# The edge attention stage of a graph network kernel: table loads on SyncE, predicated carry, head piece fetched at the end, reciprocal roots on VectorE

## The chip, the cores and the metric

The kernel runs on one core of a Trainium2 chip, in float32. The metric is the device time of one execution in microseconds. The kernel before was timed three times.

## The reference: what is computed

A graph has N = 100000 nodes with 128 features and E = 50000 edges, sorted by destination. First a two-layer graph attention network with four heads runs on the normalised and clipped features and is added to them. Then comes an edge attention block with a feed-forward network. The change touches the attention of that block. With `h` the layer-normalised rows it computes, cut to what matters:

```python
Q, K, V = h @ WQ.T, h @ WK.T, h @ WV.T
s = concat([deg[dst] - deg[src], coords[dst] - coords[src]])
xi = relu(Q[dst] + K[src] + s @ WS.T)
logits = xi @ w_a
alpha = exp(logits - max over the edges of dst) / (their sum + 1e-9)
v_mix = V[src] + xi @ WE.T
z = zeros(N, 128).at[dst].add(alpha[:, None] * v_mix)
z = z * (1 + sigmoid(deg[:, None] * w_g + b_g))
```

The rows that enter are normalised twice: once in front of the block (and clipped at zero), once as its first step. Each normalisation needs a reciprocal root of a variance per row.

## The kernel before

The kernel is written engine by engine: each engine has its own instruction queue, and semaphores order them. It runs through stages one after another: set-up (weights turned, edge tables built), a first pass over all nodes, attention layer 1, attention layer 2, the edge stage (`edge_attention`), a feed-forward pass over all nodes, and a last scaling pass.

In the edge stage the 50000 edges lie as 125 partitions of 400 consecutive edges. One step takes B = 4 edges of each partition, so there are NB = 100 steps. Since edges are sorted by destination, a segment of edges with one destination is a run within a partition (or crosses into the next). The softmax is a running one: a maximum and a weighted sum are carried from edge to edge, and when a segment ends its row is scattered to the table `tab_z`. Segments that cross partitions are joined after the last step from the state at each partition's end and from `F`, the state where the partition's first segment ends (its head piece).

The helper `run_steps` turns a list of pairs (lag, stage function) into a software pipeline: in turn n an engine runs, in the order of the list, each stage for step n - lag. So the list is the order of work on that engine, and the lag says how many turns a stage stands behind. `need` and `wait_ge` are waits on semaphores, `Chain.put` raises a semaphore after an instruction and `Chain.sync` waits until all put so far are done, so that an instruction may read what the one before it wrote. `stand_alone` raises a semaphore in an instruction of its own, and that instruction bears the waits in front of it.

What a step does, by engine and line:

- SyncE loads the old destination rows into `DR` (line 736), one DMA a step.
- GpSimd copies the step's source indices (line 747) and keep flags (749) out of tables that lie whole in SBUF, issues four indirect gathers of source rows into `XX` (750 and 751, by the helper at line 233), copies the scatter indices (767) and three flags (769), computes two reciprocal roots by a power of -0.5 (`rsqrt2`, line 762, and `rsqrt1`, line 758), each on 8 values per partition, and issues four indirect scatters of finished rows (776).
- ScalarE masks the old rows by the keep flag (`mask`, line 220), subtracts means (855), scales (862), moves transposed rows out of PSUM (832, 833), clips (838), takes the gate's tanh (849) and the exponentials (844), and weighs the values (877 to 880).
- TensorE transposes rows (792, 794), projects them (802 to 807), and computes values and logits (817 to 819).
- VectorE runs, in this order: `scale` (940 to 944), `take` (means and variances: eight line 917 and the helper `moments`, lines 85 to 95), `centre` (the same after clipping: 927, 929, lines 85 to 97), `carry` (destination rows: an edge that continues a segment takes the row of the edge before, line 228 four times, and line 907), `args` (running maximum, lines 959 to 967) and `main` (running sums: line 978 per edge, and after each one line 980, which adds the state to `F` where the head piece ends; then the division and the gate, 712 to 718).

The order of the stages on each engine is the list given to `run_steps`:

```python
run_steps(pool, NB, [(0, fetch), (7, flags), (3, rsqrt2), (1, rsqrt1), (10, write_rows)], DEEP)
run_steps(v, NB, [(4, scale), (1, take), (3, centre), (0, carry), (8, args), (9, main)], DEEP)
```

Attention layer 2, which stands before the edge stage and isn't changed, also gathers four rows and scatters four per step on GpSimd (lines 233 and 434); its tables, old rows and states are loaded and stored by SyncE (lines 357 to 391).

Of the kernel before, what the change touches and what calls it, by code (L numbers as in the profile page):

```python
# [19 lines left out]
P = 128  # L20
# [618 lines left out]
def edge_attention(nc, k):  # L639
# [5 lines left out]
    T, NB, N = k.T, k.NB, k.N  # L645
# [6 lines left out]
    K_MAIN = 2 * B + 4  # L652
    W = k.W
    used = []
    with ExitStack() as ctx, ExitStack() as blocks:
# [3 lines left out]
        def sem(name):  # L659
            if name.rstrip("0123") in k.by_pool_dma:  # L660
# [3 lines left out]

        IB = sb("IB", [EP, SLOTS, B], I32)
        OB = sb("OB", [EP, SLOTS, B], I32)
        FB = sb("FB", [EP, SLOTS, B, 3])
        KF = sb("KF", [EP, SLOTS, B, 2])
        DR = sb("DR", [EP, SLOTS, B, P])
# [5 lines left out]
        vpe, mu, vu, r1, rr = (sb(n, [EP, DEEP, R]) for n in ("vpe", "mu", "vu", "r1", "rr"))  # L675
# [6 lines left out]
        GE = sb("GE", [EP, SLOTS, B, P])  # L682
# [7 lines left out]
        ST = sb("ST", [EP, SLOTS, B, HS])  # L690
# [6 lines left out]
        gat = [sem(f"gat{s}") for s in range(SLOTS)]  # L697
        dr_in = [sem(f"dr_in{s}") for s in range(SLOTS)]
        keep_in, carry_steps, masked, weighed = (sem(n) for n in ("keep_in", "carry_steps", "masked", "weighed"))
        K_CARRY = 1 + B  # L700
        rows_from = k.dst_rows[1].rearrange("(p t) f -> p t f", t=T)
        rows_out = [sem(f"rows_out{s}") for s in range(SLOTS)]
        (idx_in, flags_in, r1_in, r2_in, tr_done, hT_ready, mm_done, xi_ready, v_done, exp_done,
         take_steps, centre_steps, scale_steps, args_steps, main_steps, init, join_out, gj_arg, gj_exp, passed, u_ready, h_ready, gate_done, gate_ready) = (
            sem(n) for n in ("idx_in", "flags_in", "r1_in", "r2_in", "tr_done", "hT_ready", "mm_done", "xi_ready", "v_done",
                             "exp_done", "take_steps", "centre_steps", "scale_steps", "args_steps", "main_steps", "init", "join_out",
                             "gj_arg", "gj_exp", "passed", "u_ready", "h_ready", "gate_done", "gate_ready"))
        k.join_ps = (pS, pD)

        def finish(v, c, acc, n, out, dn, ge):  # L710

            c.put(v.tensor_scalar(dn, acc[:, :, C], 1e-9, 2.0, ALU.add, ALU.mult))
            c.sync()
            c.put(v.reciprocal(dn, dn))
            c.sync()
            c.put(v.tensor_tensor(out, acc[:, :, 0:C], dn.unsqueeze(2).to_broadcast([EP, n, C]), ALU.mult))
            c.sync()
            c.put(v.scalar_tensor_tensor(out, ge, 3.0, out, ALU.add, ALU.mult))

        def join_finish(v, c, acc, n, out):  # L720
# [8 lines left out]
            nc, k, "e_", H, C, ST[:, (NB - 1) % SLOTS, B - 1].unsqueeze(1), F[:, :].unsqueeze(1), ctx, sem, (main_steps, NB * K_MAIN), None, join_finish)  # L729
# [3 lines left out]
        def _(sp):  # L733
            def load_rows(st):
                need(sp, carry_steps, (st.m - 3) * K_CARRY)
                sp.dma_start(DR[:, st.slot], rows_from[:, bass.ds(st.m * B, B), :]).then_inc(dr_in[st.slot], 16)

            run_steps(sp, NB, [(0, load_rows)], DEEP)

        @block.gpsimd  # L740
        def _(pool):
            last_row = pool.to_reg(N - 1)

            def fetch(st):
# [11 lines left out]
            def rsqrt1(st):  # L756
                pool.wait_ge(take_steps, (st.m + 1) * K_TAKE)
                pool.tensor_tensor(r1[:, st.wslot], vpe[:, st.wslot], k.half[0:EP, 0:R], ALU.pow).then_inc(r1_in, 1)

            def rsqrt2(st):  # L760
                pool.wait_ge(centre_steps, (st.m + 1) * K_CENTRE)
                pool.tensor_tensor(rr[:, st.wslot], vu[:, st.wslot], k.half[0:EP, 0:R], ALU.pow).then_inc(r2_in, 1)

            def flags(st):
                s = st.slot
                need(pool, rows_out[s], 16 * B * st.k)
                pool.tensor_copy(OB[:, s], k.idx[:, bass.ds(st.m * B, B), 4])
                need(pool, main_steps, (st.m - 3) * K_MAIN)
                pool.tensor_copy(FB[:, s], k.flag[:, bass.ds(st.m * B, B), 2:5]).then_inc(flags_in, 1)

            def write_rows(st):
                pool.wait_ge(flags_in, st.m + 1)
# [6 lines left out]
            run_steps(pool, NB, [(0, fetch), (7, flags), (3, rsqrt2), (1, rsqrt1), (10, write_rows)], DEEP)  # L779
# [5 lines left out]
        def _(pe):  # L785
            def turn(st):
                s = st.slot
# [34 lines left out]
            run_steps(pe, NB, [(8, values), (6, turn), (7, project)], DEEP)  # L822
# [3 lines left out]
        def _(act):  # L826
# [19 lines left out]
            def gate(st):  # L846
                act.wait_ge(gate_done, st.m + 1)
                need(act, main_steps, (st.m - 3) * K_MAIN)
                act.activation(GE[:, st.slot], pG[0:EP, :].rearrange("p (t f) -> p t f", t=B), ACT.Tanh, scale=0.5).then_inc(gate_ready, 1)

# [7 lines left out]
            def scale_rows(st):  # L858

                act.wait_ge(scale_steps, (st.m + 1) * K_SCALE)  # L860
                for i in range(R):
                    last = act.activation(XX[:, st.wslot, i], XX[:, st.wslot, i], ACT.Identity, bias=nmr[:, st.wslot, i:i + 1],
                                          scale=rr[:, st.wslot, i:i + 1])
                last.then_inc(h_ready, 1)

            def mask(st):
                act.wait_ge(dr_in[st.slot], 16 * (st.k + 1))
# [902 lines left out]
```

## Time and profile before

| | |
|---|---|
| median of three runs | 7781.83 us (7778.04 to 7789.61) |
| profiled execution, its own time | 7783.45 us |
| span of the profiled execution | 7781.7 us |
| busy in the span | TensorE 76%, VectorE 72%, GpSimd 62%, ScalarE 38% |
| edge stage | from about 4036 to 5767 us of the span |

The span runs from the first to the last instruction of one execution taken by the hardware profiler. Busy time is that of instructions with work; waits, register and branch instructions don't count. An engine can be busy and not set the time, so the waits have to be read with it. For indirect DMAs the busy time of GpSimd is the time in which it writes their descriptors; the data move later, on the DMA engines.

### The profile page before, as it was taken

How to read it: one execution, taken by the hardware profiler on the slowest of the kernel's cores; microseconds unless marked ns; L12 is line 12 of the kernel's file. 1: busy time of each engine (PE TensorE's matmuls, PEld its weight loads, DVE VectorE, ACT ScalarE, POOL GpSimd, SP SyncE). 2: the span in 40 equal slices, each digit the busy share in tenths (PEclk: the TensorE clock that was granted, in tenths of full speed). 3: DMA queues.
4: the chain of work that ended last, by engine and by line, in shares of the span. 5: the costliest groups of instructions: out<-in, count | busy, mean ns of one | idle time of the engine just before them, and what ended most of it. 6: DMA issues, size and time to landing. Idle time of an engine off the chain costs nothing. (4 is left out here: it accounts for less than half of the span.)

```text
span 7781.7 us, 121119 instructions
## 1 busy us (share of the span) xinstructions
PE 5945.9 (76%) x25323; PEld 4250.5 (55%) x25323; DVE 5608.8 (72%) x22445; ACT 2972.3 (38%) x6784; POOL 4863.4 (62%) x4223
## 2 busy tenths in 40 slices
PE   6999777777777599989946676666669999999900
PEld 3555566666666577777735555555544444444400
DVE  7998344444444487777857777777779999999876
ACT  4666111111111132222216666666655554455400
POOL 2222788888888688888868888888854444444400
PEclk9999666666666677777766667667679999999955
DMA  7999444444444344444431111111112222222299
GB/s 259 365 363 355 117 121 120 119 122 121 120 121 120 102 119 118 117 117 117 117 84 44 42 41 42 41 41 43 38 51 97 97 97 94 96 97 97 82 396 396
DMA packets 842688, 1020.77 MB, mean 131 GB/s; under 512 B 302166, under 2 KB 470641, under 8 KB 842340
## 3 DMA queue, kind: packets, MB, share of 16 engines
q1 hardware_dynamic: 569636, 780.66, 29.4%
q0 software_dynamic: 244480, 185.48, 9.9%
q10 hardware_dynamic: 28224, 51.39, 1.7%
q14 instruction: 301, 2.47, 0.1%
q8 instruction: 47, 0.77, 0.0%
HBM read 466.18 MB, written 571.55 MB: 133 GB/s over the span
## 5 line engine op out<-in xcount | busy, mean ns | idle before, releaser
L578 DVE TENSOR_TENSOR g_MH<-g_MH 125x4 f32<-125x4 f32 x200 | 33.2, 166 | 940.9 <-PE g_pL L499 926.3
L1130 PE MATMUL f_pH<-f_hT,F1T 128*128 128x512 f32 x1568 | 706.5, 593 | 0.0
L1136 PE MATMUL f_pF<-f_GT,F2T 128*128 128x512 f32 x1568 | 705.3, 592 | 0.0
L1051 POOL TENSOR_TENSOR f_r<-f_vu,half 128x4 f32<-128x4 f32 x196 | 199.6, 1018 | 792.1 <-DVE f_vu L95 792.1
L817 PE MATMUL e_pV<-WVT,e_hT 128*125 128x128 f32 x800 | 301.5, 479 | 514.0 <-ACT e_xiT L838 512.7
L233 POOL DMA_INDIRECT e_XX<-tab_x,e_IB x400 | 515.9, 1290 | 179.8 <-issue 169.2
L233 POOL DMA_INDIRECT g_XS<-tab_h,g_IB x400 | 540.8, 1352 | 124.0 <-issue 104.0
L233 POOL DMA_INDIRECT g_XS<-tab_xx,g_IB x400 | 517.2, 1293 | 124.2 <-issue 123.3
L233 POOL DMA_INDIRECT g_XD<-tab_xx,g_IB x400 | 514.7, 1287 | 122.0 <-issue 122.0
L525 ACT ACTIVATE g_ST<-g_MH 125x16 f32<-125x16 f32 x200 | 46.5, 233 | 1415.9 <-DVE g_A L591 1415.9
L434 POOL DMA_INDIRECT tab_h<-g_O,g_OB x400 | 499.3, 1248 | 125.8 <-issue 99.6
L1163 ACT ACTIVATE f_GT<-f_pH,fb 128x512 f32<-128x512 f32 x784 | 539.0, 687 | 100.6 <-PE f_pH L1130 98.3
L434 POOL DMA_INDIRECT tab_x<-g_O,g_OB x400 | 493.1, 1233 | 131.7 <-issue 130.2
L467 PE MATMUL g_pTs<-ident,g_XS 125*128 125x125 f32 x800 | 150.0, 319 | 548.6 <-DMA g_XD<-tab_xx,g_IB 441.9
L776 POOL DMA_INDIRECT tab_z<-e_O,e_OB x400 | 488.0, 1220 | 115.3 <-issue 114.7
L1635 POOL TENSOR_TENSOR rstd<-vpe,half 128x4 f32<-128x4 f32 x196 | 205.2, 1047 | 551.1 <-DVE vpe L95 551.1
L817 PEld LDWEIGHTS e_pV<-WVT,e_hT 128*125 128x125 f32 x800 | 206.3, 317 | 532.1 <-issue 469.7
L467 PEld LDWEIGHTS g_pTs<-ident,g_XS 125*128 125x128 f32 x800 | 101.3, 160 | 696.6 <-DMA g_XD<-tab_xx,g_IB 505.0
L1130 PEld LDWEIGHTS f_pH<-f_hT,F1T 128*128 128x128 f32 x1568 | 283.3, 191 | 282.4 <-issue 282.4
L1136 PEld LDWEIGHTS f_pF<-f_GT,F2T 128*128 128x128 f32 x1568 | 282.7, 190 | 281.7 <-issue 281.7
L499 PE MATMUL g_pL<-g_bent_att,g_lr 128*125 128x4 f32 x1600 | 386.2, 312 | 0.0
L498 PE MATMUL g_pL<-g_bent_att,g_lr 128*125 128x4 f32 x1600 | 381.9, 309 | 0.0
(422 smaller groups left out, 18532.4 us busy)
## 6 DMA issues: line engine op xcount, KB each, us to landing
tab_xx<-X SPq DMA_DIRECT2D x196, 512.0 KB, 4.6
tab_st<-g_ST SPq DMA_DIRECT2D x200, 265.6 KB
tab_z<-g_zero SPq DMA_DIRECT2D x100, 512.0 KB, 6.1
X<-in_x SPq DMA_DIRECT2D x196, 256.0 KB, 4.5
tab_h<-H1N SPq DMA_DIRECT2D x196, 256.0 KB, 4.5
tab_x<-X SPq DMA_DIRECT2D x196, 256.0 KB, 4.7
f_X<-tab_x SPq DMA_DIRECT2D x196, 256.0 KB
f_Z<-tab_z SPq DMA_DIRECT2D x196, 256.0 KB
```

What stands on the lines that cost most here:

```text
L233: return pool.indirect_dma_start(to, None, table, bass.IndirectOffsetOnAxis(index, 0), bounds_check=last_row, oob_is_err=False)
L434: pool.indirect_dma_start(out_t, bass.IndirectOffsetOnAxis(OB[:, st.slot, t:t + 1], 0), O[:, st.slot, t], None, bounds_check=last_row, oob ...
L467: last = nc.tensor.transpose(to[:, t * EP:(t + 1) * EP], rows[:, s, t], k.ident[0:EP, 0:EP])
L498: nc.tensor.matmul(pL[p][0:EP, at:at + H], lr[:, p, 0, edges], bent_att[:, :], start=False, stop=False)
L499: last = nc.tensor.matmul(pL[p][0:EP, at + H:at + 2 * H], lr[:, p, 1, edges], bent_att[:, :], start=False, stop=True)
L776: pool.indirect_dma_start(k.z_t[0:N, :], bass.IndirectOffsetOnAxis(OB[:, st.slot, t:t + 1], 0), O[:, st.slot, t], None, bounds_check=last_ ...
L817: nc.tensor.matmul(pV[p][0:EP, t * P:(t + 1) * P], hT[:, st.slot, 0, t * EP:(t + 1) * EP], W["WVT"][:, :], start=True, stop=False)
L1051: pool.tensor_tensor(r2[:, st.slot], vu[:, st.slot], k.half[:, 0:J], ALU.pow).then_inc(r2_in, 1)
L1130: nc.tensor.matmul(pH[c][:, :], k.F1T[:, c], hT[:, st.slot % 2], start=True, stop=True).then_inc(up_done, 1)
L1136: last = nc.tensor.matmul(pF[:, :], k.F2T[:, c], GT[:, st.slot % 2, c], start=c == 0, stop=c == 3)
L1163: act.activation(GT[:, st.slot % 2, c], pH[c][:, :], ACT.Gelu, bias=k.fb1[:, c:c + 1]).then_inc(gelu_ready, 1)
L1635: pool.tensor_tensor(rstd[:, st.slot], vpe[:, st.slot], half[:, 0:J], ALU.pow).then_inc(rstd_ready, 1)
```

## The change

The edge stage is rewritten in these points:

- The source indices, the scatter indices, the flag that starts a segment (as an offset of -1e30 to the running maximum) and the flag "inside a segment" come from tables in HBM by SyncE, one small DMA each per step, in place of GpSimd's copies. The set-up stores two more tables for that and no longer builds the two that lay whole in SBUF.
- The old destination rows are loaded straight into `XX`. ScalarE's mask goes; VectorE's carry becomes four `copy_predicated`, which overwrite a row with the one before it where the edge is inside a segment.
- The two powers on GpSimd become a stage `roots` on VectorE: both variances lie side by side in `V` (16 values per partition), a first guess is made on the bits as integers, and three Newton steps of three instructions each follow.
- The four sums into `F` per step go. SyncE stores the state of each step to a table, and after the last step GpSimd gathers the head piece from it.
- Some copies on VectorE become maxima of a tensor with itself, and one `tensor_scalar` becomes a `scalar_tensor_tensor`. The order and lags of the stages change on all engines.

```diff
@@ edge_attention: constants @@
-    K_MAIN = 2 * B + 4
+    K_MAIN = B + 4
+    K_CARRY = 1 + B
+    K_ROOT = 10
...
-            c.put(v.tensor_scalar(dn, acc[:, :, C], 1e-9, 2.0, ALU.add, ALU.mult))
+            den_in = acc[:, :, C]
+            c.put(v.scalar_tensor_tensor(dn, den_in, 2e-9, den_in, ALU.add, ALU.add))
@@ sync @@
-            def load_rows(st):
-                need(sp, carry_steps, (st.m - 3) * K_CARRY)
-                sp.dma_start(DR[:, st.slot], rows_from[:, bass.ds(st.m * B, B), :]).then_inc(dr_in[st.slot], 16)
-            run_steps(sp, NB, [(0, load_rows)], DEEP)
+            def load_index(st):
+                need(sp, gat[st.slot], 16 * B * st.k)
+                stand_alone(sp, loads_passed)
+                sp.dma_start(IB[:, st.slot], in_rows[:, steps(st), 0]).then_inc(idx_in[st.slot], 16)
+            def load_old(st):
+                need(sp, tr_done, st.m - 7)
+                stand_alone(sp, loads_passed)
+                sp.dma_start(XX[:, st.wslot, B:R], rows_from[:, steps(st), :]).then_inc(old_in[st.wslot], 16)
...
+            def store_state(st):
+                sp.wait_ge(main_steps, (st.m + 1) * K_MAIN)
+                stand_alone(sp, loads_passed)
+                sp.dma_start(st_rows[:, steps(st), :], ST[:, st.wslot]).then_inc(st_out[st.wslot], 16)
+            run_steps(sp, NB, [(0, load_index), (2, load_old), (2, load_inner), (9, load_offset), (12, load_out), (14, store_state)], DEEP)
@@ gpsimd @@
             def fetch(st):
                 s = st.slot
-                need(pool, gat[s], 16 * B * st.k)
-                pool.tensor_copy(IB[:, s], k.idx[:, bass.ds(st.m * B, B), 0]).then_inc(idx_in, 1)
-                need(pool, carry_steps, (st.m - 3) * K_CARRY)
-                pool.tensor_copy(KF[:, s], k.flag[:, bass.ds(st.m * B, B), 0:2]).then_inc(keep_in, 1)
-                pool.wait_ge(idx_in, st.m + 1)
+                pool.wait_ge(idx_in[s], 16 * (st.k + 1))
...
-            def rsqrt1(st):
-            def rsqrt2(st):
-            def flags(st):
...
-            run_steps(pool, NB, [(0, fetch), (7, flags), (3, rsqrt2), (1, rsqrt1), (10, write_rows)], DEEP)
+            run_steps(pool, NB, [(0, fetch), (11, write_rows)], DEEP)
+            for s in range(DEEP):
+                pool.wait_ge(st_out[s], 16 * ((NB - 1 - s) // DEEP + 1))
+            pool.wait_ge(head_clear, 1)
+            gather(pool, F[:, :], k.se_t, k.idxE[:, 0:1], pool.to_reg(E - 1)).then_inc(head_in, 16)
@@ tensor @@
-            run_steps(pe, NB, [(8, values), (6, turn), (7, project)], DEEP)
+            run_steps(pe, NB, [(6, turn), (7, project), (8, values)], DEEP)
@@ scalar @@
-            run_steps(act, NB, [(0, mask), (5, scale_rows), (2, centre_rows), (6, affine_rows), (7, relu_xi), (7, gate), (8, exps), (8, weigh)], DEEP)
+            run_steps(act, NB, [(2, centre_rows), (5, scale_rows), (6, affine_rows), (9, exps), (7, relu_xi), (7, gate), (9, weigh)], DEEP)
@@ vector @@
             def carry(st):
-                carry_rows(v, c, lambda t: XX[:, st.wslot, B + t], DR[:, s], KF[:, s],
-                           [(t, XX[:, st.wslot, B + t - 1] if t else back_row[:, :]) for t in range(B)])
-                c.put(v.tensor_copy(back_row[:, :], XX[:, st.wslot, R - 1]))
+                for t in range(B):
+                    stand_alone(v, carry_passed)
+                    c.put(v.copy_predicated(XX[:, st.wslot, B + t], KB[:, s, t:t + 1].to_broadcast([EP, P]),
+                                            XX[:, st.wslot, B + t - 1] if t else back_row[:, :]))
+                    c.sync()
+                c.put(v.tensor_tensor(back_row[:, :], XX[:, st.wslot, R - 1], XX[:, st.wslot, R - 1], ALU.max))
...
+            def roots(st):
+                v.wait_ge(centre_steps, (st.m + 1) * K_CENTRE)
+                need(v, root_steps, st.m * K_ROOT)
+                c = cr.at(st.m * K_ROOT)
+                x = V[:, st.wslot].rearrange("p a r -> p (a r)")
+                c.put(v.tensor_scalar(YI[:, :], x.bitcast(I32), -0.5, 1597463007.0, ALU.mult, ALU.add))
+                c.sync()
+                y = YI[:, :].bitcast(F32)
+                for i, to in enumerate((YA[:, :], YA[:, :], Y[:, st.wslot])):
+                    c.put(v.scalar_tensor_tensor(YT[:, :], y, -0.5, y, ALU.mult, ALU.mult))
+                    c.sync()
+                    c.put(v.tensor_tensor(YT[:, :], YT[:, :], x, ALU.mult))
+                    c.sync()
+                    c.put(v.scalar_tensor_tensor(to, YT[:, :], 1.5, y, ALU.add, ALU.mult))
+                    c.sync()
+                    y = to
...
-                    c.put(v.scalar_tensor_tensor(F[:, :], ST[:, s, t], FB[:, s, t, 2:3], F[:, :], ALU.mult, ALU.add))
...
-            run_steps(v, NB, [(4, scale), (1, take), (3, centre), (0, carry), (8, args), (9, main)], DEEP)
+            run_steps(v, NB, [(9, args), (1, carry), (1, take), (3, centre), (4, roots), (4, scale), (10, main)], DEEP)
@@ build: set-up and first pass @@
+                sp.dma_start(offset_t.rearrange("(p t) f -> p t f", t=T), offset_sb[:, :, :]).then_inc(tables_out, 16)
+                sp.dma_start(inner_t.rearrange("(p t) f -> p t f", t=T), inner_sb[:, :, :]).then_inc(tables_out, 16)
```

## Rows read from the trace of the kernel before

**Rows 1.** The page's first line: span of the profiled execution.

```profile
span 7781.7 us, 121119 instructions
```

**Rows 2.** Windows, mid edge stage: PE, PEld, DVE, ACT, POOL busy (instructions), clock, DMA, GB/s.

```profile
4400.00:4600.00 200.00, 140.52 (x588) 111.70 (x589) 154.84 (x702) 124.18 (x367) 165.39 (x165) 0.62 0.16 41
```

**Rows 3.** Waits, 4300 to 5500 us: total us, times, longest.

```profile
ACT e_DR L220 <- POOL e_KF L749: 429.7, 70, 6.3
...
PE e_pV L817 <- ACT e_xiT L838: 396.2, 70, 7.1
DVE e_XX L228 <- ACT e_DR L220: 178.7, 70, 2.9
...
DVE e_g L940 <- POOL e_r L758: 17.1, 7, 2.5
POOL e_XX L233 <- PE e_pX L794: 4.5, 5, 0.9
```

**Rows 4.** Groups by line and shape, GpSimd, 4300 to 5500 us: count, busy us, mean ns.

```profile
L233 POOL DMA_INDIRECT e_XX<-tab_x,e_IB x280 | 361.2, 1290 | 126.5 <-issue 122.0 <-PE e_pX L794 4.5
L776 POOL DMA_INDIRECT tab_z<-e_O,e_OB x280 | 340.8, 1217 | 79.5 <-issue 79.5
L758 POOL TENSOR_TENSOR e_r<-e_vpe,half 125x8 f32<-125x8 f32 x70 | 123.1, 1758 | 0.0
...
L769 POOL COPY e_FB<-flag 125x12 f32 x66 | 13.8, 209 | 0.0
```

**Rows 5.** Timeline of GpSimd, attention layer 2: start, length in us; first gathers of two turns.

```profile
3206.37 1.34 POOL L233 DMA_INDIRECT g_XS<-tab_h,g_IB  x1 [0.30 <-DVE g_prod L609]
...
3219.20 1.39 POOL L233 DMA_INDIRECT g_XS<-tab_h,g_IB  x1 [0.30 <-issue]
```

**Rows 6.** Groups by line and shape, VectorE, 4300 to 5500 us.

```profile
L907 DVE COPY e_back_row<-e_XX 125x128 f32<-125x128 f32 x70 | 15.8, 226 | 2.4
```

**Rows 7.** Timeline of VectorE, from one turn of the edge stage.

```profile
4500.83 0.35 DVE L978 SCALAR_TENSOR_TENSOR e_ST<-e_ST,e_XE,e_Wt 125x129 f32<-125x129 f32 x1
4501.22 0.35 DVE L980 SCALAR_TENSOR_TENSOR e_F<-e_ST,e_FB,e_F 125x130 f32<-125x130 f32 x1
4501.49 0.35 DVE L978 SCALAR_TENSOR_TENSOR e_ST<-e_ST,e_XE,e_Wt 125x129 f32<-125x129 f32 x1
...
4509.93 0.17 DVE L85 TENSOR_TENSOR e_tmpm<-e_bn 125x8 f32<-125x8 f32 x1
4510.02 0.17 DVE L86 TENSOR_TENSOR e_tmpm<-e_bn 125x8 f32<-125x8 f32 x1
...
4510.61 0.17 DVE L92 SCALAR_TENSOR_TENSOR e_tmpm<-e_tmpm 125x8 f32<-125x8 f32 x1
4510.81 0.47 DVE L95 TENSOR_SCALAR e_vpe<-e_tmpm 125x8 f32<-125x8 f32 x1
...
4515.06 1.13 DVE L228 SCALAR_TENSOR_TENSOR e_XX<-e_XX,e_KF,e_DR 125x128 f32<-125x128 f32 x3
```

**Rows 8.** Line 89 over the whole span: ns min/median/max, first and last start.

```profile
L89 DVE TENSOR_SCALAR f_mean<-f_tmpm x196: 169/170/172, 5775.6 to 7359.7; 128x4 f32<-128x4 f32 x196
...
L89 DVE TENSOR_SCALAR e_mu<-e_tmpu x100: 171/547/624, 4066.8 to 5697.3; 125x8 f32<-125x8 f32 x100
```

**Rows 9.** Lines 718 and 188, VectorE: ns min/median/max, first and last start.

```profile
L718 DVE SCALAR_TENSOR_TENSOR e_O<-e_GE,e_O x100: 691/692/694, 4138.1 to 5750.1; 125x512 f32<-125x512 f32 x100
...
L188 DVE TENSOR_TENSOR e_j_total<-e_j_f x1: 294/294/294, 5756.3 to 5756.3; 125x129 f32<-125x129 f32 x1
```

**Rows 10.** Timeline of SyncE, one turn of layer 2: first and last of seven issues.

```profile
3206.05 0.28 SPq L357 DMA_DIRECT2D g_IB<-tab_in  x1
...
3209.40 0.41 SPq L391 DMA_DIRECT2D tab_st<-g_ST  x1
```

**Rows 11.** DMA issues, the edge stage's gathers: count, median us to landing.

```profile
e_XX<-tab_x,e_IB POOLq DMA_INDIRECT x400, 3.6
```

**Rows 12.** Timeline of GpSimd at the end of the edge stage: its last scatter.

```profile
5762.60 1.19 POOL L776 DMA_INDIRECT tab_z<-e_O,e_OB  x1 [0.30 <-issue]
```

More of the change, by code:

```diff
@@ L663, in sem, with ring @@
             return used[-1]
+        def ring(name, n=SLOTS):
+            return [sem(f"{name}{s}") for s in range(n)]
         IB = sb("IB", [EP, SLOTS, B], I32)
         OB = sb("OB", [EP, SLOTS, B], I32)
-        FB = sb("FB", [EP, SLOTS, B, 3])
-        KF = sb("KF", [EP, SLOTS, B, 2])
-        DR = sb("DR", [EP, SLOTS, B, P])
+        NB_ = sb("start_offset", [EP, SLOTS, B])
+        KB = sb("inner", [EP, SLOTS, B], I32)
         back_row = sb("back_row", [EP, P])
@@ L674, in edge_attention @@
         bnu, tmpu = sb("bnu", [EP, R, 6]), sb("tmpu", [EP, 3, R])
-        vpe, mu, vu, r1, rr = (sb(n, [EP, DEEP, R]) for n in ("vpe", "mu", "vu", "r1", "rr"))
+        V = sb("V", [EP, DEEP, 2, R])
+        mu = sb("mu", [EP, DEEP, R])
+        Y = sb("Y", [EP, DEEP, 2 * R])
+        YI = sb("YI", [EP, 2 * R], I32)
+        YA, YT = sb("YA", [EP, 2 * R]), sb("YT", [EP, 2 * R])
         eps2 = sb("eps2", [EP, R])
@@ L696, in edge_attention @@
         pV = [ctx.enter_context(nc.psum_tensor(f"e_pV{i}", [P, 512], F32)) for i in range(2)]
[L697 to L700, printed above, removed]
-        rows_from = k.dst_rows[1].rearrange("(p t) f -> p t f", t=T)
[L702 to L707, printed above, removed]
+        gat, rows_out = ring("gat"), ring("rows_out")
@@ L708, in edge_attention, with steps @@
+        rows_from = k.dst_rows[1].rearrange("(p t) f -> p t f", t=T)
+        st_rows = k.se_t.rearrange("(p t) f -> p t f", t=T)
+        in_rows, out_rows, offset_rows, inner_rows = (x.rearrange("(p t) f -> p t f", t=T) for x in (k.in_t[1], k.out_t[0], k.offset_t, k.inner_t))
         k.join_ps = (pS, pD)
+        def steps(st):
+            return bass.ds(st.m * B, B)
         def finish(v, c, acc, n, out, dn, ge):
-            c.put(v.tensor_scalar(dn, acc[:, :, C], 1e-9, 2.0, ALU.add, ALU.mult))
+            den_in = acc[:, :, C]
+            c.put(v.scalar_tensor_tensor(dn, den_in, 2e-9, den_in, ALU.add, ALU.add))
@@ L847, in gate @@
                 act.wait_ge(gate_done, st.m + 1)
-                need(act, main_steps, (st.m - 3) * K_MAIN)
-                act.activation(GE[:, st.slot], pG[0:EP, :].rearrange("p (t f) -> p t f", t=B), ACT.Tanh, scale=0.5).then_inc(gate_ready, 1)
+                need(act, main_steps, (st.m - 7) * K_MAIN)
+                act.activation(GE[:, st.wslot], pG[0:EP, :].rearrange("p (t f) -> p t f", t=B), ACT.Tanh, scale=0.5).then_inc(gate_ready, 1)
             def centre_rows(st):
@@ L970, in main @@
             def main(st):
-                s, prev, p = st.slot, (st.slot - 1) % SLOTS, st.slot % 2
+                s, w, prev, p = st.slot, st.wslot, (st.wslot - 1) % DEEP, st.slot % 2
                 v.wait_ge(weighed, st.m + 1)
@@ L1538, in _ @@
                 c.sync()
-                c.put(v.tensor_tensor(idx[:, :, 4], tmp[:, :], now, ALU.add))
                 c.put(v.tensor_tensor(out_sb[0][:, :, 0], tmp[:, :], now, ALU.add))
@@ L1729, in build @@
         k.EA, k.ET, k.F1T, k.F2T, k.N, k.NB, k.NBm, k.NG, k.NT, k.S1T = EA, ET, F1T, F2T, N, NB, NBm, NG, NT, S1T
-        k.S2T, k.T, k.W, k.WS6, k.ZR, k.a, k.col, k.fb1, k.flag, k.gsum = S2T, T, W, WS6, ZR, a, col, fb1, flag, gsum
-        k.half, k.ident, k.idx, k.idxP, k.ones, k.row, k.rows_of, k.seb1, k.srow, k.tail_ones = half, ident, idx, idxP, ones, row, rows_of, seb1, srow, tail_ones
+        k.S2T, k.T, k.W, k.WS6, k.ZR, k.a, k.col, k.fb1, k.gsum = S2T, T, W, WS6, ZR, a, col, fb1, gsum
+        k.half, k.ident, k.idxP, k.ones, k.row, k.rows_of, k.seb1, k.srow, k.tail_ones = half, ident, idxP, ones, row, rows_of, seb1, srow, tail_ones
         k.WG6 = WG6
```

113 lines of the change are left out of this document (59 added, 54 removed).

## Prediction

> **What bounds the kernel now.** The profiled execution took 7783.45 us, of which the span is 7781.7 us [rows 1]; the median of the three runs shown, 7781.83 us, lies 1.6 us below it. I sum against the profiled execution.
>
> The change lies in the edge stage. I first read the table of windows, to see which engine is full there: in a stretch from the middle of the stage GpSimd is busy 165 of 200 us, VectorE 155, TensorE 141, ScalarE 124 [rows 2]. Shares do not settle it, so next come the waits of a stretch of 1200 us, in which 70 turns run, 17.14 us each [rows 3]. GpSimd waits for others 4.5 us in all. ScalarE waits 429.7 us for the copy of the keep flags that GpSimd makes (line 749), VectorE in turn 178.7 us for the rows that ScalarE masks with them, and 17.1 us for GpSimd's roots. So everybody waits, directly or by one step, for GpSimd's queue.
>
> The groups of GpSimd say what fills it [rows 4]: per turn four gathers at 1.29 us, four scatters at 1.22, two powers at 1.76 and four small copies at about 0.2 (of either one stands). That is 10.0 + 3.5 + 0.8 = 14.3 us, and with the 0.3 us that stands before each of eight indirect DMAs 16.7; the last 0.4 goes to steps between. The queue is full: GpSimd sets the turn.
>
> **The change part by part.** *GpSimd.* The powers and copies go, 4.3 us a turn, and only eight indirect DMAs stay. The second attention layer shows that queue in this very form: four gathers and four scatters repeat after 3219.20 - 3206.37 = 12.83 us [rows 5]. So GpSimd could turn in 12.8 us, and the next engine in line decides.
>
> *VectorE now.* In the 70 turns it waits for others 178.7 + 17.1 = 195.8 us, 2.8 per turn [rows 3]. The rest, 17.1 - 2.8 = 14.3 us, is its own chain, the small gaps between dependent steps included. From there I count what changes.
>
> *F sums go.* Four instructions of line 980. They do not cost their 0.35 us: from one line 978 to the next it is 0.66 us with line 980 between [rows 7], and a dependent chain of like instructions without anything between, line 228, steps by (1.13 - 0.35) / 2 = 0.39 us. So 4 x 0.27 = 1.1 us go.
>
> *Roots come.* Ten dependent instructions on 16 elements. Dependent small ones are 0.20 us apart (line 92 to line 95), independent ones 0.09 (lines 85, 86) [rows 7]. All ten here depend on the one before, so 2.0 us, and 0.2 for the longer tile and for the first one, of which more below: 2.2. Lower end 2.0; upper end 2.9, with 0.24 for a step and a stall of 0.45.
>
> *Carry.* Four predicated copies take the place of four multiply-adds of 0.35 us. The trace has no such copy. The nearest rows: the plain copy of the same size, 0.23 us [rows 6], below; two passes of a two-input instruction, 0.70, above; I take 0.35, since it too streams two inputs of 128 elements. Before each stands a semaphore step that bears the wait; I give it 0.03 (0 to 0.05). The copy that ends the chain, 0.226 us, becomes a two-input maximum, which took 0.294 at nearly that size [rows 9]. The chain was 4 x 0.39 + 0.23 = 1.79 us and becomes 4 x (0.35 + 0.04 + 0.03) + 0.29 = 1.97: +0.2 us; the ends are -0.4 and +1.7.
>
> *Sum.* 14.3 - 1.1 + 2.2 + 0.2 = 15.6 us; the replaced copies of one to four elements and the reordered scale step change it by hundredths. I take 15.55. VectorE, not GpSimd, is then late, and GpSimd should wait some 2.5 us a turn for its scatter rows.
>
> *Shared port.* Lines 89 are small one-input scalings. In the feed-forward pass, where GpSimd issues no indirect DMA, they take 0.17 us, in the edge stage 0.55 in the median and 0.62 at most, the twin alike [rows 8]. So VectorE loses 0.37 us twice a turn while GpSimd writes out an indirect DMA. The first root step is of that kind too. I leave the 0.74 as it is and allow 0.1 for the third, because line 95, a like instruction, met a DMA for only 0.3 us in one turn [rows 7] and the phase between the engines will move.
> On this the Trainium skill (SBUF — State Buffer, "Who interferes with whom") says that a one-input instruction in its two-port mode and GpSimd lock each other out of a shared pair of ports, and that the later one waits out the other's whole instruction. The trace agrees that there is a lock; that it lasts a whole DMA no row here shows. By that rule the sum would be the one of the third rival.
>
> *ScalarE and TensorE.* ScalarE loses four masking instructions, and its other groups keep their waits a turn or more ahead of VectorE, so I count nothing; it was 62% busy [rows 2]. TensorE idles 396.2 / 70 = 5.7 us a turn at its first wait alone [rows 3], so its work is 11.5 us at a mean granted clock of 0.62 [rows 2]; were all of it done at the lower level, 0.5, it would be 14.3 us, still under 15.55. Its new order asks for nothing of the same turn but the logits' buffer, which VectorE's first stage frees.
>
> *SyncE.* Six issues a turn in place of one. In the second layer it issues seven within 3.8 us (3206.05 to 3209.40 and 0.41 more) and then waits [rows 10], in a turn of 12.8 us. Each load may run three turns ahead. Cost nothing; without that cover a landing would be added, 3.6 us by that of a gather [rows 11].
>
> *Once only.* One more lag: fill turns stay near 10 us (VectorE's four first stages instead of GpSimd's gathers and powers), and there is one more, +8. The head piece: GpSimd gathers it behind its last scatter, a slot of 1.6 us [rows 4], then its landing; the join, which ran hidden beside the last scatters (the last starts at 5762.6, the last output was computed at 5750.8) [rows 9, 12], comes after: +5, between 2 and 10. The set-up loses some copies and gains two stores: 0, give or take 3.
>
> *Total.* From first to last output 99 turns pass in 1612.0 us [rows 9]; at 17.14 they would be 1697, so the last ones, with empty stages, are short. I count 88 full turns: 88 x (17.14 - 15.55) = 140 us saved; less 8 and 5 leaves 127. 7783.45 - 127 = 7656 us, and 7655 beside the median.
>
> **The rivals.** *A new wait* (0.12). The hand-over between TensorE, ScalarE and VectorE (values before logits, logits before values) or a late load takes up half of the gain. For it: TensorE's long wait is on ScalarE, and the orders of three engines change at once. Against it: each stage asks for results of the turn before. Turn 16.35: 88 x 0.8 = 70, less 13: 7726 us.
>
> *The predicated copy runs in two passes* (0.07). For it: no row shows its speed. Against it: every 128-element instruction here is done in 0.23 to 0.35 us. Carry then costs 4 x (0.70 + 0.04 + 0.05) + 0.29 = 3.45 us, 1.66 more than now where I counted 0.2, so the turn is 17.0 and the single costs remain: about 7785 us, no change.
>
> *The lock is long* (0.07, the slower side). Place: the three one-input steps per turn (lines 89 twice, first root step). If each waits out a whole indirect DMA, 1.25 us, the turn is 15.55 - 0.74 - 0.1 + 3.75 = 18.45 us, and 88 x 1.3 + 13 = 128 us are lost: about 7910 us. It decides from the point where the three wait for 2.3 us together, against 0.74 for two now. Against it: no line 89 in the stage took over 0.62 us [rows 8].
>
> *More gain* (0.08). The stalls at lines 89 go as the phase moves and the predicated copy costs like a plain one: 15.55 - 0.84 - 0.6 = 14.1 us, 88 x 3.04 - 13 = 254: about 7530 us.
>
> **How the numbers follow.** My forecast has 0.66. Its own range, by the bounds of roots, carry and stalls taken by halves, is a turn of 14.8 to 16.4, 7590 to 7735 us. The rival of the new wait lies inside; the range I give is 7585 to 7745 and leaves out most of the two slow rivals and of the fast one. About 0.2%, 16 us, is what a measurement of this kernel can tell from no change. Faster: 0.66 + 0.11 + 0.08 = 0.85; the two-pass copy and scraps of others make 0.07 same; the long lock and a part of the two-pass case 0.08 slower.
>
> **What would show it.** Right: in the middle of the stage the turn is 15 to 16 us; no engine waits for a GpSimd power or copy; GpSimd waits for VectorE's output rows; VectorE's waits for others are under 0.3 us a turn; predicated copies near 0.35 us and root steps 0.2 apart. Wrong: VectorE still waiting 1 us or more a turn (then look who released it: ScalarE, a load, TensorE), predicated copies of 0.6 us or more, lines 89 or the first root step above 0.7 us on average, or a turn near 12.8, which would say that VectorE's chain overlaps more than I read.

## The result, and the profile after

The changed kernel takes 7661.17 us in the median of four runs (7657.53 to 7663.08), the kernel before 7783.78 beside it (7778.04 to 7789.61): a ratio of 0.9842, 95% interval 0.9825 to 0.9859. That is 122.6 us less; 7655 was predicted, 127 less, in a range of 7585 to 7745. The profiled execution of after took 7663.08 us. First the page's span and, in the same stretch as [rows 2], the windows (busy time of PE, PEld, DVE, ACT, POOL with the number of instructions, then clock, DMA share and GB/s):

```profile
span 7661.6 us, 122705 instructions
...
4400.00:4600.00 200.00, 145.13 (x629) 117.41 (x630) 168.56 (x829) 123.09 (x355) 126.80 (x103) 0.66 0.26 63
```

GpSimd has fallen from 165 to 127 us of 200, VectorE has risen from 155 to 169. The waits of the same 1200 us as [rows 3] (in all, times, longest), in which 76 turns run instead of 70:

```profile
POOL tab_z L797 <- DVE e_O L730: 268.8, 72, 6.4
...
DVE e_XX L927 <- DVE e_XX L927: 24.3, 152, 0.3
...
DVE e_MH L1001 <- issue: 21.0, 8, 2.7
DVE e_nmr L982 <- DVE e_Y L971: 14.4, 72, 0.2
```

The arrow has turned round. GpSimd, which nobody kept waiting, waits 268.8 / 72 = 3.7 us in nearly every turn for VectorE's output rows. VectorE, which waited 178.7 / 70 = 2.6 us a turn for ScalarE, waits for no other engine; what is left are its own steps (lines 927 and 982 wait for VectorE itself) and a stop of 2.6 us, eight times, in front of line 1001, for which no engine is named. GpSimd's groups, beside [rows 4], hold eight indirect DMAs a turn and nothing else:

```profile
L233 POOL DMA_INDIRECT e_XX<-tab_x,e_IB x305 | 390.4, 1280 | 92.9 <-issue 92.9
L797 POOL DMA_INDIRECT tab_z<-e_O,e_OB x304 | 366.4, 1205 | 350.4 <-DVE e_O L730 268.8 <-issue 81.6
```

VectorE's groups (count, busy us, mean ns, idle before) and two pieces of its timeline show the new instructions, beside [rows 6 to 8]:

```profile
L927 DVE COPY_PREDICATED e_XX<-e_inner,e_XX 125x128 f32<-125x128 int32 x228 | 70.5, 309 | 35.4 <-DVE e_XX L927 24.3
...
L95 DVE TENSOR_SCALAR e_V<-e_tmpm 125x8 f32<-125x8 f32 x76 | 27.0, 355 | 2.6
L950 DVE TENSOR_SCALAR e_eps<-e_V 125x8 f32<-125x8 f32 x76 | 23.2, 305 | 0.2
...
L930 DVE TENSOR_TENSOR e_back_row<-e_XX 125x128 f32<-125x128 f32 x76 | 22.2, 292 | 2.6
L963 DVE TENSOR_SCALAR e_YI<-e_V 125x16 int32<-125x16 int32 x76 | 15.6, 205 | 0.0
L89 DVE TENSOR_SCALAR e_mu<-e_tmpu 125x8 f32<-125x8 f32 x76 | 13.3, 175 | 2.6
L89 DVE TENSOR_SCALAR e_nmean<-e_tmpm 125x8 f32<-125x8 f32 x76 | 13.3, 175 | 2.6
```

```profile
4506.20 0.17 DVE L963 TENSOR_SCALAR e_YI<-e_V 125x16 int32<-125x16 int32 x1
4506.41 0.17 DVE L967 SCALAR_TENSOR_TENSOR e_YT<-e_YI 125x16 f32<-125x16 f32 x1
4506.62 0.18 DVE L969 TENSOR_TENSOR e_YT<-e_YT,e_V 125x16 f32<-125x16 f32 x1
4506.83 0.17 DVE L971 SCALAR_TENSOR_TENSOR e_YA<-e_YT,e_YI 125x16 f32<-125x16 f32 x1
...
4514.15 0.30 DVE L927 COPY_PREDICATED e_XX<-e_inner,e_back_row 125x128 f32<-125x128 int32 x1
4514.60 0.31 DVE L927 COPY_PREDICATED e_XX<-e_inner,e_XX 125x128 f32<-125x128 int32 x1 [0.15 <-DVE e_XX L927]
```

Root steps start 0.21 us apart, all but alike. A predicated copy takes 0.31 us, and the next one, which needs its row, starts 0.45 us after its start: 0.15 us lie between the two, where a semaphore step of its own stands. Both lines 89 have lost their stalls, and lines 95 and 950 have taken some over.

The end of the stage, beside [rows 9, 12]: the output line of VectorE over the whole stage (ns min/median/max, first and last start), then the timeline of GpSimd and VectorE behind the last output.

```profile
L730 DVE SCALAR_TENSOR_TENSOR e_O<-e_GE,e_O x100: 691/692/693, 4142.0 to 5617.1; 125x512 f32<-125x512 f32 x100
```

```profile
5627.39 1.19 POOL L797 DMA_INDIRECT tab_z<-e_O,e_OB  x1 [0.30 <-issue]
5628.88 1.29 POOL L233 DMA_INDIRECT e_F<-tab_se,idxE  x1 [0.30 <-issue]
5632.08 0.16 DVE L172 TENSOR_TENSOR e_j_max<-e_F,e_j_max 125x1 f32<-125x1 f32 x1 [11.99 <-DMA e_F<-tab_se,idxE]
...
5638.43 1.21 POOL L210 DMA_INDIRECT tab_z<-e_OJ,idxP  x1 [8.26 <-DVEq L192]
```

The last output is computed 133 us earlier (5617.1 against 5750.1). The join now waits for the head piece, and GpSimd waits 8.26 us for the join, which before ran beside the last scatters. By the first load of the next stage (the source tile of the feed-forward pass, SyncE; before, then after, first and last start) 125.3 us of the 133 remain:

```profile
L1030 SPq DMA_DIRECT2D f_X<-tab_x x196: 327/333/984, 5771.0 to 7338.6; - x196
```

```profile
L1071 SPq DMA_DIRECT2D f_X<-tab_x x196: 328/333/1240, 5645.7 to 7214.0; - x196
```

### The profile page after: what moved, and what is told of

Read it like the earlier page. It is cut to its first block and busy times, and to the rows that moved or that the text cites. A ratio compares the mean times of both kernels' runs of the same rounds, so it can differ in the third digit from the quotient of the medians.

```text
span 7661.6 us, 122705 instructions
## 1 busy us (share of the span) xinstructions
PE 5942.4 (78%) x25323; PEld 4245.6 (55%) x25323; DVE 5622.0 (73%) x23038; ACT 2857.9 (37%) x6384; POOL 4438.8 (58%) x3625
## 5 line engine op out<-in xcount | busy, mean ns | idle before, releaser
L797 POOL DMA_INDIRECT tab_z<-e_O,e_OB x400 | 482.3, 1206 | 468.9 <-DVE e_O L730 268.8
L886 ACT ACTIVATE e_XX<-e_XX,e_nmr,e_Y 125x128 f32<-125x128 f32 x800 | 318.5, 480 | 268.0 <-DVE e_ex L986 268.0
L499 PE MATMUL g_pL<-g_bent_att,g_lr 128*125 128x4 f32 x1600 | 385.2, 311 | 0.0
```

The lines of the kernel that those rows point to most:

```text
L499: last = nc.tensor.matmul(pL[p][0:EP, at + H:at + 2 * H], lr[:, p, 1, edges], bent_att[:, :], start=False, stop=True)
L797: pool.indirect_dma_start(k.z_t[0:N, :], bass.IndirectOffsetOnAxis(OB[:, st.slot, t:t + 1], 0), O[:, st.slot, t], None, bounds_check=last_ ...
```

## The experiments

The theory: before, GpSimd's queue set the turn; after, VectorE's own chain does, with a stop at the end of its loop that I had not counted. Turns below are means of 56 in the middle of the stage, seven full rounds of VectorE's loop of 8 turns, between starts of the output line: 17.16 us before, 15.84 after. Each kernel had four to eleven timed runs beside the kernel before on the same chip; ratios are to that.

**The powers back on GpSimd**

```diff
-[..., (3, centre), (4, roots), (4, scale), (10, main)]     # VectorE
+[..., (3, centre), (4, scale), (10, main)]
-[(0, fetch), (11, write_rows)]                             # GpSimd
+[(0, fetch), (4, powers), (11, write_rows)]
```

> The changed kernel with the two powers back on GpSimd (lag 4, between gathers and scatters), all else as changed. Theory (GpSimd's queue set the turn before, VectorE's chain sets it now): GpSimd does eight indirect DMAs, about 12.5 us, and 3.5 us of powers, 16.0 to 16.2 us a turn; VectorE loses its 2.3 us of roots and falls to 13.4. GpSimd is the bound again: turn 16.1 against 15.7, some 30 us slower than the changed kernel, near 7690. Rival 1 (only VectorE's chain counts, now and before): 88 x 2.3 = 205 us faster than the changed kernel, near 7455. Rival 2 (the gain is from loads, masks and order, the roots don't matter): 7661, no difference.

Measured: 7679.13 us (7677.05 to 7682.15), ratio 0.9868 [0.9853, 0.9883], 18 us above the changed kernel. The turn is 16.03 us, GpSimd waits for no other engine and VectorE waits again (waits of VectorE, then a group of GpSimd):

```profile
DVE e_nmr L968 <- POOL e_Y L795: 184.3, 74, 3.0
```

```profile
L795 POOL TENSOR_TENSOR e_Y<-e_V,half 125x8 f32<-125x8 f32 x150 | 248.6, 1664 | 2.3
```

GpSimd is the bound again, as the theory had it, and rival 1 (near 7455) falls. Rival 2 is nearer to the truth than I thought: the ten root steps gain only some 0.2 us a turn once the copies, the loads and the sums have moved, and 104 of the 123 us are there without them. Two powers take 3.3 us of a queue that has about 3.5 to spare, and cost VectorE 2.5 us of waiting where the steps cost 2.3.

**The sums back on VectorE**, into a tile that nobody reads.

```diff
 c.put(... ST ..., ALU.mult, ALU.add))
 c.sync()
+c.put(v.scalar_tensor_tensor(F2[:, :], ST[:, w, t], XE[:, s, 1, t:t + 1], F2[:, :], ALU.mult, ALU.add))
```

> The changed kernel with four multiply-adds per step into a tile that nobody reads, where the sums into F stood before. Theory (VectorE's chain sets the turn): each adds 0.27 us, 1.1 us a turn, 88 x 1.1 = 97 us: near 7757. Rival (VectorE has slack, the turn is set by a hand-over between engines): below 10 us, near 7665.

Measured: 7782.98 us (7771.27 to 7791.06), ratio 0.9998 [0.9989, 1.0007]: the whole gain is gone, 26 us more than I expected. The turn is 17.18 us, 1.34 more. Seven turns of eight are 1.1 longer, as predicted; the rest is a second stop of 1.5 to 3.5 us at each loop end, in the carry (line 929), a few us behind the one at line 1003:

```profile
DVE e_XX L929 <- issue: 22.7, 26, 3.5
DVE e_MH L1003 <- issue: 21.3, 8, 2.9
```

**Two Newton steps instead of three**

```diff
-for ... in enumerate((YA[:, :], YA[:, :], Y[:, st.wslot])):
+for ... in enumerate((YA[:, :], Y[:, st.wslot])):
```

> The changed kernel with two Newton steps in place of three, so the roots are less exact. Theory (VectorE's chain sets the turn): three dependent steps of 0.21 us go, 0.63 us a turn, 88 x 0.63 = 55 us faster: near 7606. Rival (VectorE has slack): 7661.

Measured: 7653.08 us (7649.79 to 7657.89), ratio 0.9836 [0.9822, 0.9849]. A miss for the theory as I had it: seven turns of eight fall from 15.5 to 15.0 us in the mean, but the eighth rises from 18.4 to 22.9, and the mean of a round is no shorter, 16.00 against 15.84. The 8 us come from the turns ahead of the loop and behind it. What was lost stands in one wait, 7.4 to 9.0 us at each loop end:

```profile
DVE e_MH L1001 <- issue: 62.7, 9, 9.0
```

**The kernel before without its F sums** (the head piece is left out)

```diff
-c.put(v.scalar_tensor_tensor(F[:, :], ST[:, s, t], FB[:, s, t, 2:3], F[:, :], ALU.mult, ALU.add))
```

> The kernel before with the four sums into F left out (the head piece is missing in the join). Theory (GpSimd's queue sets the turn there): VectorE only waits 1.1 us longer per turn, no change, 7784 give or take 16. Rival (VectorE's chain set the turn before as well, and the leaving out of the sums is the gain): 88 x 1.1 = 97 us faster, near 7687.

Measured: 7798.99 us (7792.65 to 7808.84), ratio 1.0021 [1.0012, 1.0030]. The sums whose return cost 122 us in the changed kernel give nothing here when they go: VectorE only waits longer for GpSimd (wait). It is even 16 us slower: one of GpSimd's two powers became longer and the other shorter (groups of GpSimd), together 3.71 us a turn against 1748 + 1758 ns before, and 0.2 x 88 is 18 us. Why they did is open.

```profile
DVE e_g L940 <- POOL e_rr L762: 58.4, 64, 2.4
```

```profile
L762 POOL TENSOR_TENSOR e_rr<-e_vu,half 125x8 f32<-125x8 f32 x70 | 145.8, 2083 | 0.0
L758 POOL TENSOR_TENSOR e_r<-e_vpe,half 125x8 f32<-125x8 f32 x70 | 114.2, 1631 | 0.0
```

**The kernel before with the roots on VectorE**, and **the same without the F sums**

```diff
-(7, flags), (3, rsqrt2), (1, rsqrt1), (10, write_rows)             # GpSimd
+(7, flags), (10, write_rows)
-[(4, scale), (1, take), (3, centre), (0, carry), ...]              # VectorE
+[(4, roots), (4, scale), (1, take), (3, centre), (0, carry), ...]
```

> The kernel before with one part of the change alone: the reciprocal roots by Newton steps on VectorE in place of GpSimd's powers. The F sums, the flags copied by GpSimd, the masking on ScalarE and the loads stay. Theory (GpSimd's queue set the turn of 17.14 us; without its two powers, 3.5 us, it could turn in about 13.6, so VectorE's own chain decides): 14.3 + 2.3 us of roots + 0.3 for the standing at the loop's edge that was hidden = 16.9 us, 88 x 0.25 = 22 us less: about 7760 us (7745 to 7780), with VectorE the bound and its waits for others gone. Rival (the table loads by SyncE and the predicated carry matter too, since ScalarE still waits for the flags behind the indirect DMAs): no gain or a loss, 7784 or more, with VectorE still waiting over 1 us a turn for ScalarE.

> The kernel before with the roots on VectorE and without the sums of line 980 (so the head piece is left out of the result). Loads, flags and masking stay as before. Theory (the gain is the powers off GpSimd, paid for by the sums off VectorE): the turn is that of the changed kernel, 15.6 to 15.8 us, and without the head's gather at the end: about 7655 us (7635 to 7680). Rival (the predicated carry and SyncE's loads are needed for the gain: flags come late behind the indirect DMAs): turn 16.5 us or more, 7720 us or more, VectorE waiting for ScalarE's masked rows.

Measured: the roots alone 7733.45 us (7731.42 to 7738.15), ratio 0.9936 [0.9923, 0.9950]; with the sums gone too 7679.73 us (7670.30 to 7681.97), ratio 0.9864 [0.9848, 0.9879]. In both, GpSimd waits for VectorE's rows and VectorE no longer for ScalarE: a gain does not need the loads by SyncE or the predicated carry, and the rival falls. The first did better than my range, with a turn of 16.71 us instead of 16.9: one of the two lines 89 lost its stall (mean 188 ns, the other 422). The second lies at the upper edge of its range: seven turns of eight take 15.6 us, but the loop's end costs 4.5 to 5.5 us instead of 2.6 (VectorE's wait, first the one, then the other):

```profile
DVE e_YI L937 <- issue: 19.8, 8, 2.6
```

```profile
DVE e_YI L937 <- issue: 38.7, 8, 5.5
```

Together: the sums alone +16 us, the roots alone -51, both -105, the whole change -123. In the kernel before, the sums pay only once the roots have left GpSimd's queue. But the shares look different from the other end: with all other edits in and the powers left on GpSimd the gain is already 104 us (the first experiment). Either set of edits takes enough off GpSimd's queue to bring the turn to 16.0 to 16.3 us, and the other set then adds 18 us. So neither the roots nor the other edits (SyncE's loads, the predicated carry, the copies that left GpSimd) are the gain by themselves, and those others were not taken apart.

**VectorE's 100 turns written out**, its loop gone, and **the same with two Newton steps**

```diff
-[(9, args), (1, carry), (1, take), (3, centre), (4, roots), (4, scale), (10, main)], DEEP)
+[(9, args), (1, carry), (1, take), (3, centre), (4, roots), (4, scale), (10, main)], DEEP, 100)   # 100 x 8 turns in a loop body: no full round, so all is written out
```

> The changed kernel with VectorE's 100 turns of an edge stage written out, without its loop of 8 turns; the other engines keep theirs. Theory (VectorE's standing of 2.6 us at the first instruction behind the loop's end is the jump, its instructions being fetched anew): 9 edges x 2.6 us per long stage go, 20 to 25 us: 7638 us (7630 to 7650), and the regular turn stays 15.4. Rival A (the standing is a wait for another engine's loop): unchanged, 7661. Rival B (instructions of a straight stretch come no faster than those behind a jump, so the fetch is only spread or comes more often): 7661 or more.

> The changed kernel with two Newton steps in place of three (the roots are less exact) and VectorE's 100 turns written out. With the loop, two steps gave 0.55 us on seven turns of eight and lost it at the loop's edge. Theory (VectorE's chain is the bound and the edge is the jump): both gains come, 7661 - 23 - 88 x 0.55 = 7590 us (7580 to 7605). Rival (something else bounds the mean turn at 15.75 us, as TensorE's or GpSimd's work, and the edge only makes it visible): 7650 us or more.

Measured: 7614.80 us (7613.08 to 7622.18), ratio 0.9786 [0.9773, 0.9799], and 7554.08 us (7547.05 to 7560.49), ratio 0.9705 [0.9692, 0.9718]. Without the loop there is no stop: 46 us less, turn 15.17. And now two Newton steps bring what they had been said to bring: another 61 us, turn 14.53. So VectorE's chain is the bound, and with the loop the gain of two steps was lost at the loop's end alone. Both times lie below my ranges: the 46 us are twice what I expected. The other half is in small stops such as line 982's, 0.2 us in each turn with the loop and 0.4 us in all without (VectorE's groups, after, then this kernel):

```profile
L982 DVE SCALAR_TENSOR_TENSOR e_nmr<-e_mu,e_Y 125x8 f32<-125x8 f32 x76 | 12.7, 167 | 14.7 <-DVE e_Y L971 14.4
```

```profile
L982 DVE SCALAR_TENSOR_TENSOR e_nmr<-e_mu,e_Y 125x8 f32<-125x8 f32 x79 | 13.3, 168 | 7.5 <-DVE e_Y L971 0.4
```

**16 turns in the loop instead of 8**

```diff
-..., (4, scale), (10, main)], DEEP)
+..., (4, scale), (10, main)], DEEP, 2)
```

> The changed kernel with 16 turns instead of 8 in VectorE's loop. Written out in full, the turn lost the 0.33 us of the loop's edge and 0.26 us more in small standings ahead of instructions such as line 982. Theory (the first is the jump, the second the waits whose value is worked out in a register, which stay in any loop): half of the edges go, 5 x 2.6 = 13 us: 7648 us (7640 to 7655), and line 982 still stands 0.2 us in each turn. Rival (a jump over a longer body costs more, by its length): 7661 or more, with 5 us or more at each edge.

Measured: 7652.21 us (7646.18 to 7655.35), ratio 0.9833 [0.9819, 0.9846]; 9 us less, where 13 was the theory; the fastest run of the changed kernel is only 2 us above the slowest here, so the waits say more than the time. Every edge still costs 2.6 to 2.8 us (wait below), so the stop does not grow with the body, and line 982 keeps its 0.2 us in each turn. These small stops therefore belong to the loop itself: there a wait's value is worked out in a register, in the straight code it is a constant. That this is their cause is my reading; no run changes it alone.

```profile
DVE e_nmr L982 <- DVE e_Y L971: 12.7, 64, 0.2
DVE e_MH L1001 <- issue: 8.1, 3, 2.8
```

**The loop moved to other addresses**: two Newton steps, the loop of 8 turns, and 100 fills of a spare tile ahead of the stage.

```diff
+for i in range(100):
+    v.memset(spare[:, i:i + 1], 0.0)
```

> The changed kernel with two Newton steps and its loop of 8 turns, and 100 small fills of a spare tile ahead of VectorE's edge stage: they do nothing but move the loop's instructions to other addresses (the roots are less exact). With two steps alone VectorE stood 7.4 to 9.0 us at each of the loop's edges, where the kernel with three steps stood 2.6. Theory (how long it stands hangs on where the loop's code lies): the standing is clearly another one, most likely 2.5 to 5.5 us as in all other kernels with this loop, and the time falls by 88/8 x 2 to 5 us, less about 5 us for the fills: 7605 to 7640 us. Rival (the standing belongs to the faster turn: something that VectorE had run ahead of is caught up there): 7 to 9 us still, 7650 to 7665 us.

Measured: 7616.85 us (7609.71 to 7624.37), ratio 0.9790 [0.9776, 0.9803], 36 us below the same kernel without the fills, though it does more. The stop at the maximum's line falls from 7.4 to 9.0 us to 2.6 to 2.9, and a second one of 1.6 to 3.1 us appears at the carry, as in the kernel with the sums back (VectorE's waits, then the timeline of one loop end):

```profile
DVE e_XX L930 <- issue: 24.7, 36, 3.1
...
DVE e_MH L1004 <- issue: 21.6, 8, 2.9
```

```profile
4451.36 0.16 DVE L1004 TENSOR_TENSOR e_MH<-e_MH 125x1 f32<-125x1 f32 x1 [2.90 <-issue]
...
4457.54 0.30 DVE L930 COPY_PREDICATED e_XX<-e_inner,e_XX 125x128 f32<-125x128 int32 x1 [3.08 <-issue]
```

The rival (a debt of the faster turn) falls: the other seven turns are no longer than without the fills (14.8 us against 15.0), and yet the two stops together are 4.2 to 6.0 us. The fills take 2.5 us ahead of the stage, the first output comes at the same time (4140.2 us against 4140.5), and the work is the same. Besides the place of the code only the place of the tiles behind the spare one can have moved; so the place of the code is the likely cause, though no run moves it alone. The Trainium skill (Runtime: NRT & Kernel Launch, "Instruction fetch mechanics") says that instructions are fetched in order in fixed blocks and that a taken branch to code outside the blocks at hand has to fetch before it goes on. The runs agree: the stops come at the loop's end or a few us behind it, are gone with the loop, and are others where code stands ahead of it. The page gives no price; here it is 2.4 to 9.0 us an edge.

**The root steps between other instructions**, in the loop of 8 turns and written out: each step stands in front of one of the next turn's eight statistics, the last two behind them.

```diff
 for i in range(R):
+    root_step()          # issues the next of the ten steps
     c.put(v.bn_stats(bn[:, i], XX[:, st.wslot, i]))
+while held:
+    root_step()
```

> The changed kernel with the ten root steps no longer in a row: each stands between two of the next turn's eight independent statistics instructions, so that a step need not wait out the one before it. The loop of 8 turns stays. Theory (VectorE's chain is the bound, and a dependent step costs 0.21 us where an independent one costs 0.1): 1.0 us less on seven turns of eight, 88 x 1.0 = 88 us, 7573 us; but as with two Newton steps the standing at the loop's edge may eat most of it, by up to 6 us an edge: between 7573 and 7640 us. Rival (a step costs the same wherever it stands): 7661 or more.

> The changed kernel with the root steps between the next turn's statistics instructions and VectorE's 100 turns written out. Theory (both gains come, since GpSimd could turn in 12.8 us): 7615 - 88 = 7527 us (7505 to 7550), a turn near 14.1 us, all roots exact. Rival (another engine or hand-over stops it at the 14.5 us that two Newton steps gave): 7555 us or more.

Measured: 7546.97 us (7546.23 to 7553.29), ratio 0.9703 [0.9690, 0.9716], and 7518.87 us (7508.20 to 7520.89), ratio 0.9662 [0.9648, 0.9675], with all three Newton steps. The first is better than the theory's best by 26 us; the loop's end did not grow (2.6 us). The second lies in its range, at a turn of 14.10 us, and is the fastest version found, 142 us below the changed kernel. A step now costs 0.08 us (timeline of VectorE, turns written out):

```profile
4506.43 0.29 DVE L941 BATCH_NORM_STATS2 e_bn<-e_XX 125x6 f32<-125x128 f32 x1
4506.64 0.16 DVE L971 SCALAR_TENSOR_TENSOR e_YT<-e_YI 125x16 f32<-125x16 f32 x1
4506.71 0.28 DVE L941 BATCH_NORM_STATS2 e_bn<-e_XX 125x6 f32<-125x128 f32 x1
4506.92 0.16 DVE L972 TENSOR_TENSOR e_YT<-e_YT,e_V 125x16 f32<-125x16 f32 x1
4506.99 0.28 DVE L941 BATCH_NORM_STATS2 e_bn<-e_XX 125x6 f32<-125x128 f32 x1
```

The statistics start 0.28 us apart with a step between them; in the changed kernel eight in a row take 1.64 us (line 952 in the last timeline of the next section), so without a step they start some 0.2 us apart. The wait of a step for the one before it is hidden behind them.

## Why the prediction was right, point by point

*GpSimd was the bound, VectorE becomes it.* Right, by the waits of after and by three pairs of runs: sums taken away before (nothing) and put back after (122 us lost); roots moved alone (-51) and with the sums (-105); two steps with the loop gone (-61). Only the powers' return to the finished kernel shows little (18 us), since GpSimd without its copies turns in 16.03 us even with them.

*VectorE's chain.* Its stages, means per turn from the timeline of 70 turns before and 76 after, with waits for other engines taken out:

| us | before | after | change | predicted |
|---|---|---|---|---|
| args and scale | 2.15 | 2.27 | +0.1 | 0 |
| carry | 1.79 | 2.15 | +0.36 | +0.2 |
| take and centre | 5.98 | 5.41 | -0.57 | 0 |
| roots | 0 | 2.33 | +2.33 | +2.2 |
| main | 4.44 | 3.62 | -0.82 | -1.1 |
| sum | 14.36 | 15.78 | +1.4 | +1.25 |

The sum came out 0.2 above the 15.55 predicted, by errors that partly cancelled:

- *Main.* In the median it fell from 4.38 to 3.31, by 1.07, as predicted from the step of line 228. In the mean the loop's end takes 2.6 / 8 = 0.33 back. I did not count that, and I misread a row: the 17.1 us that [rows 3] put down to GpSimd's power before line 940, and that I took out of VectorE's chain, are this stop. It comes in every eighth turn only, and the power that line 940 needs, line 762's of the same step, had ended 2.65 us earlier, where in most other turns it ends 0.1 to 0.4 us before line 940 (timeline of the kernel before):

```profile
4503.30 1.77 POOL L762 TENSOR_TENSOR e_rr<-e_vu,half 125x8 f32<-125x8 f32 x1
4507.70 0.19 DVE L940 TENSOR_TENSOR e_g<-e_XX,e_r 125x32 f32<-125x32 f32 x1 [2.42 <-POOL e_r L758]
```

  The stop was always there and cost next to nothing: in those turns VectorE's wait at line 228 shrank from 2.7 to 2.9 us to 0.6 to 0.9.
- *Carry.* The copy is quicker than I took it (0.31, not 0.35), the gap between two of them wider (0.15, where I had 0.04 + 0.03). The rival of two passes is out.
- *The stalls.* I left 0.74 us in place and added 0.1. The lines 89 lost theirs, and the stages got shorter by 0.57 in all, although lines 95 and 950 are now longer: what follows those does not need them and starts while they stand (timeline below: line 952 starts at 4519.05, lines 95 and 950 end at 4519.26). Half of the rival "more gain" came true. Of the long lock nothing did: over the whole stage (ns min/median/max, first and last start) the longest line 89 took 0.670 us, the longest first root step 0.598, against 0.17 undisturbed and a gather of 1.28.

```profile
L89 DVE TENSOR_SCALAR e_mu<-e_tmpu x100: 170/171/670, 4062.7 to 5567.1; 125x8 f32<-125x8 f32 x100
...
L963 DVE TENSOR_SCALAR e_YI<-e_V x100: 171/174/598, 4071.7 to 5575.2; 125x16 int32<-125x16 int32 x100
```

  Where a step falls within GpSimd's DMA decides whether it stalls (timeline of after):

```profile
4518.07 1.19 POOL L797 DMA_INDIRECT tab_z<-e_O,e_OB  x1 [0.30 <-issue]
4518.39 0.17 DVE L89 TENSOR_SCALAR e_nmean<-e_tmpm 125x8 f32<-125x8 f32 x1
4518.87 0.39 DVE L95 TENSOR_SCALAR e_V<-e_tmpm 125x8 f32<-125x8 f32 x1
4518.97 0.30 DVE L950 TENSOR_SCALAR e_eps<-e_V 125x8 f32<-125x8 f32 x1
4519.05 1.64 DVE L952 BATCH_NORM_STATS2 e_bnu<-e_XX 125x6 f32<-125x128 f32 x8
```

  Over the stage of after 128 steps of lines 89, 95, 950 and 963 began in the first 0.5 us of an indirect DMA, and none took over 0.20 us; 159 began 0.6 to 0.9 us into one, and all took 0.30 to 0.60 and ended within 0.03 us of its end. Before it was the same (101 and 166, line 927 for 950). So a stall lasts to the end of the DMA, but only steps in its second half stall, and the change moved the lines 89 out of that half. The rule behind that rival (the Trainium skill, SBUF — State Buffer, "Who interferes with whom"), read as a stall of a whole DMA, isn't borne out: no such step here waited more than 0.50 us.
- *Roots.* 0.21 a step, as taken; the wait in front of line 982 adds 0.2.

*A new wait.* None came. No engine kept VectorE waiting, and the new orders of ScalarE and TensorE and SyncE's six issues cost nothing that the trace shows.

*Once only.* The last output came 133.0 us earlier, where 140 - 8 = 132 was predicted; the fuller turn (0.2 x 88 = 18 us less gain) was made up at both ends, where the short turns shrank too: 1612.0 - 1475.1 = 136.9 us were saved from first to last output, and the first came 3.9 us later. The tail cost 7.7 us where I had 5: the price of the join behind the gather, between the 2 and the 10 given. The rest of the program, unchanged, took 5 us more in this execution.

So the mechanism held, and the nearness of the total, 6 us, owes something to luck: the loop's end and the dearer carry (+0.5 us a turn) against the vanished stalls (-0.6). The upper end of my range does not follow from its own rule either: half of each bound of roots and carry gives a turn of 15.55 + 0.35 + 0.75 = 16.65 us, not 16.4. Nothing here hangs on it.

## What to carry to other kernels

When the queue that sets the turn is unloaded, add up the next engine's whole chain, and look for what its present waiting hides: a stop at the end of a loop is free as long as it lies inside a wait. Dependent small steps cost their latency, 0.21 us here; put between independent instructions they cost 0.08, which was worth 114 us here, nearly as much as the whole change. Where one edit alone shows nothing, try it with the edit that makes room for it, or undo it in the finished kernel.

## What the hardware showed beyond that

- A loop's end on VectorE stopped it 2.6 us in one kernel and 7.4 to 9.0 in another whose body has 24 instructions and their waits less; with 100 fills ahead of it there were two stops, 4.2 to 6.0 us together. How the place of the code would give the length is open.
- Two predicated copies that depend on each other, with a semaphore step of its own between them, have 0.15 us between end and start; two such multiply-adds without one had 0.39 - 0.35 = 0.04 before.
- A small one-input instruction of VectorE that began 0.6 to 0.9 us into an indirect DMA of GpSimd stood until that DMA's end; one that began in its first 0.5 us took its usual 0.17 to 0.20. So the stalls move from line to line with the phase of the two engines, and they cost less where what follows does not depend on them.
- GpSimd's power on 8 values per partition took 1631 to 2083 ns in the mean, with the kernel and the line.
